# Three score buffers in PSUM, and head outputs beside the scores

### Which function is being tuned?

```python
def attn(x, w_qkv, w_out):                    # x: (4, 4096, 1024) f32
    q, k, v = to_heads(split(x @ w_qkv))      # 16 heads of 64
    q, k = rope(q), rope(k)                   # q * cos + rotate_half(q) * sin
    scores = q @ k.T / sqrt(64)
    mask = (i >= j) & (i - j < 512)           # causal, window of 512
    return softmax(where(mask, scores, min)) @ v @ w_out

def ffn(x, W_r, W_k, W_v, mu_r, mu_k):
    x_prev = shift_by_one_token(x)
    xr = mu_r * x + (1 - mu_r) * x_prev
    xk = mu_k * x + (1 - mu_k) * x_prev
    return sigmoid(xr @ W_r.T) * (square(relu(xk @ W_k.T)) @ W_v.T)

x = x + layernorm(attn(layernorm(x), w_qkv, w_out))
x = x + layernorm(ffn(layernorm(x), W_r, W_k, W_v, mu_r, mu_k))
```

### What does the change do?

There are three score buffers of two banks each (0 to 5) from the sixth head on. A score buffer has 1024 columns, of which the scores use 640: the outputs of the heads now go into columns 640 to 1023 of the same buffers, three pairs of heads to a buffer. A pair of heads is weighted ahead of the scores that go into the same buffer in that slot. The outputs of a tile are evicted in three parts (two, three and three pairs) in place of two halves, with one reciprocal for all 16 heads. The row maximum moves one slot behind the scores in VectorE's order, and the exponential, the transpose DMA and the weighting one slot further as well. The keys' transposes, the spill, the loads and the steps after the attention have other slots, and the FFN has other slots and spreads over five and later eight PSUM banks in place of six.

```diff
--- before.py
+++ after.py
@@ -44,10 +44,10 @@
-MM_SLOT = {"x": -2, "k0": 1, "k1": 2, "q0": 3, "kt": 5, "q1": 6, "v0": 8, "qt": 9, "v1": 11, "ot": 40,
-           "w0": 44, "w1": 47}
-STEP_SLOT = {"xload": -17, "tabload": -21, "stats1": -8, "rstd1": -7, "norm1": -6, "stats2a": 46,
-             "stats2b": 48, "rstd2": 48, "nb2": 49, "apply2": 51, "add2": 52, "spill": 54}
+MM_SLOT = {"x": -3, "k0": 1, "k1": 2, "q0": 3, "kt": 6, "q1": 6, "v0": 8, "qt": 9, "v1": 11, "ot": 40, "w0": 42, "w1":
+    46}
+STEP_SLOT = {"xload": -15, "tabload": -24, "stats1": -8, "rstd1": -7, "norm1": -6, "stats2a": 43, "stats2b": 48, "rstd2":
+    48, "nb2": 48, "apply2": 50, "add2": 52, "spill": 58}
@@ -66,27 +66,28 @@
 S_OFF = 12
-EX_LAG = 2
-PT_LAG = 3
-AV_LAG = 9
-OEV_LAG = 10
+MX_LAG = 1
+PAIRED = 5
+EX_LAG = 3
+PT_LAG = 4
+AV_LAG = 10
 FK0 = 318
 FK0_STEP = 2
 FR0 = 334
-F1 = 349
          ("fr", 7), ("fv", 4), ("fv", 5), ("fv", 6), ("fv", 7)]
-EARLY_SLOT = {"stats3": 54, "rstd3": 56, "norm3": 58, "tx": 60}
-MASK_OFF = 7
-ITEM0 = {1: 319, 2: 341, 3: 366}
-ITEM_STEP = {1: 5, 2: 2, 3: 3}
-ITEM_SLOT = {"ld": -6, "stats3": -1, "rstd3": -1, "norm3": 0, "tx": 3}
-MIX_START = {1: 338, 2: 358, 3: 382}
-MIX_STEP = {1: 3, 2: 4, 3: 3}
+EARLY_SLOT = {"stats3": 54, "rstd3": 56, "norm3": 56, "tx": 63}
+MASK_OFF = 6
+ITEM0 = {1: 318, 2: 341, 3: 366}
+ITEM_STEP = {1: 5, 2: 3, 3: 3}
+ITEM_SLOT = {"ld": -7, "stats3": -2, "rstd3": -2, "norm3": 0, "tx": 3}
+MIX_START = {1: 342, 2: 358, 3: 382}
+MIX_STEP = {1: 3, 2: 5, 3: 3}
 DIF0 = 182
 DIF_STEP = 16
@@ -94,13 +95,15 @@
 DIF_LEAD = 3
 SMIX_LAG = 3
-OUT_LAG = {"ff": 2, "rstd4": 2, "nb4": 2, "t2": 3, "ob": 6, "store": 13, "res": -5}
-WF_SLOT = {"wfk": 306, "wfr": 317, "wfv": 327}
-WF_STEP = 2
+OUT_LAG = {"ff": 2, "rstd4": 2, "nb4": 2, "t2": 3, "ob": 6, "store": 7, "res": -4}
+WF_SLOT = {"wfk": 308, "wfr": 321, "wfv": 329}
+WF_STEP = 1
 CAST0 = 80
 CAST_STEP = 8
-FULL_SLOT = 332
+FULL_SLOT = 334
+
+ALL_SLOT = 346
@@ -164,7 +167,7 @@
-N_LAST = max(max(n for what, n in AT), TS * (NT - 1) + S_OFF + 15 + max(AV_LAG, OEV_LAG)) + 1
+N_LAST = max(max(n for what, n in AT), TS * (NT - 1) + S_OFF + 15 + AV_LAG + MX_LAG) + 1
@@ -200,7 +203,7 @@
                 else:
-                    bank = (6, 7, 0, 1, 2, 3)[count % 6]
+                    bank = (6, 7, 0, 2, 4)[count % 5] if n < ALL_SLOT else (6, 7, 0, 2, 4, 1, 3, 5)[count % 8]
@@ -242,8 +245,38 @@
-def group_no(t, g):
-    return (t - QT0) * 2 + g
+def score_buffer(no):
+
+    return no % 2 if no < PAIRED else no % 3
+
+
+def score_col(no):
+
+    return score_buffer(no) * 1024
+
+
+def last_user(no):
+
+    for before in range(no - 1, max(no - 5, -1), -1):
+        if score_buffer(before) == score_buffer(no):
+            return before
+    return None
+
+
+def weighted_col(t, p):
+
+    return score_col(2 * pair_no(t, p) + 1 + AV_LAG) + 640 + p // 3 * 128
+
+
+def evict_no(t, p):
+
+    return (t - QT0) * 3 + p - 5
+
+
+def evict_at(no):
+
+    t, h = divmod(no - AV_LAG, 16)
+    return evict_no(QT0 + t, h // 2) if no >= AV_LAG and h in (11, 13, 15) else None
@@ -362,13 +395,29 @@
                 bank, uses = MMI[(kind, t)][1:]
                 if uses > 0:
                     pe.wait_ge(S["free%d" % bank], uses)
-                if bank < 4 and uses == HEAD_USES.get(bank, 0):
+                if bank < 6 and uses == HEAD_USES.get(bank, 0):
                     pe.wait_ge(S["mx"], NQ * 16)
+                    if bank % 2 == 1:
+                        pe.wait_ge(S["oev"], NQ * 3)
             def wait_head(pe, bank):
                 if HEAD_USES.get(bank, 0) > 0:
                     pe.wait_ge(S["free%d" % bank], HEAD_USES[bank])
+
+            def wait_scores_read(pe, no):
+
+                last = last_user(no)
+                if last is None:
+                    wait_head(pe, 2 * score_buffer(no))
+                    wait_head(pe, 2 * score_buffer(no) + 1)
+                else:
+                    pe.wait_ge(S["mx"], min(last + 1, NQ * 16))
+                    e = evict_at(last)
+                    if e is None and last >= NQ * 16:
+                        e = evict_at(last - 3)
+                    if e is not None:
+                        pe.wait_ge(S["oev"], e + 1)
@@ -604,15 +653,11 @@
                 if h == 0:
                     pe.wait_ge(empty_sem("kt", t), empty_cnt("kt", t))
                     pe.wait_ge(empty_sem("qt", t), empty_cnt("qt", t))
-                if no >= 2:
-                    pe.wait_ge(S["mx"], no - 1)
+                wait_scores_read(pe, no)
-                    wait_head(pe, 2 * odd + 1)
-                for kb, col, nb in s_pieces(t, odd * 1024):
+                for kb, col, nb in s_pieces(t, score_col(no)):
@@ -620,18 +665,14 @@
             def weighted(pe, t, p):
                 pr = pair_no(t, p)
-                g = p // 4
                 first_kb = 1 if t == QT0 else 0
                 pe.wait_ge(ptsem(pr), 16 * (pr // PR + 1))
                 if p == 0:
                     pe.wait_ge(empty_sem("v1", t), empty_cnt("v1", t))
-                if p % 4 == 0 and group_no(t, g) < 2:
-                    wait_head(pe, 4 + g)
-                if p % 4 == 0 and group_no(t, g) >= 2:
-                    pe.wait_ge(S["oev"], group_no(t, g) - 1)
+                wait_scores_read(pe, 2 * pr + 1 + AV_LAG)
                 for odd in range(2):
                     h = 2 * p + odd
-                    col = 2048 + g * 512 + (h % 8) * 64
+                    col = weighted_col(t, p) + odd * 64
@@ -694,7 +735,7 @@
-                        pe.wait_ge(S["oev"], group_no(t, 1) + 1)
+                        pe.wait_ge(S["oev"], evict_no(t, 7) + 1)
@@ -709,12 +750,12 @@
+                    at = head_at(n, AV_LAG)
+                    if at is not None and at[1] % 2 == 1:
+                        weighted(pe, at[0], at[1] // 2)
                     at = head_at(n, 0)
                     if at is not None:
                         scores(pe, *at)
-                    at = head_at(n, AV_LAG)
-                    if at is not None and at[1] % 2 == 1:
-                        weighted(pe, at[0], at[1] // 2)
@@ -797,12 +838,28 @@
-                col = (h % 2) * 1024
+                col = score_col(no)
                 dst = (no % 4) * 640
                 ve.tensor_tensor_reduce(out=sneg[:, dst + lo:dst + 640], in0=PSf[:, col + lo:col + 640],
                                         in1=mqs[:, mcol + lo:mcol + 640], scale=-0.125, scalar=3e38,
                                         op0=ALU.add, op1=ALU.min,
                                         accum_out=nm[:, (t % 2) * 16 + h:(t % 2) * 16 + h + 1]).then_inc(S["mx"], 1)
+
+            def attended(ve, t, p):
+
+                pr = pair_no(t, p)
+                ve.wait_ge(S["av"], pr + 1)
+                if p == 5:
+                    ve.wait_ge(S["ex"], head_no(t, 15) + 1)
+                    ve.reciprocal(rl[:], rs[:, (t % 2) * 16:(t % 2) * 16 + 16])
+                    ve.drain()
+                    ve.wait_ge(S["mm"], mm_no("ot", t - 1) if t > QT0 else mm_no("v1", 2))
+                first, pairs = p % 3, p // 3 + 1
+                ve.tensor_tensor(bass.AP(onat, first * 128, [[1024, 128], [384, pairs], [64, 2], [1, 64]]),
+                                 bass.AP(PS, weighted_col(t, p) - p // 3 * 128,
+                                         [[4096, 128], [128, pairs], [64, 2], [1, 64]]),
+                                 bass.AP(rl, first * 2, [[16, 128], [6, pairs], [1, 2], [0, 64]]),
+                                 ALU.mult).then_inc(S["oev"], 1)
@@ -938,22 +995,12 @@
-                    at = head_at(n, 0)
+                    at = head_at(n, MX_LAG)
                     if at is not None:
                         row_max(ve, *at)
-                    at = head_at(n, OEV_LAG)
-                    if at is not None and at[1] % 8 == 7:
-                        t, h = at
-                        g = h // 8
-                        ve.wait_ge(S["av"], pair_no(t, h // 2) + 1)
-                        ve.reciprocal(rl[:, g * 8:g * 8 + 8], rs[:, (t % 2) * 16 + 8 * g:(t % 2) * 16 + 8 * g + 8])
-                        ve.drain()
-                        if g == 0:
-                            ve.wait_ge(S["mm"], mm_no("ot", t - 1) if t > QT0 else mm_no("v1", 2))
-                        ve.tensor_tensor(bass.AP(onat, g * 512, [[1024, 128], [64, 8], [1, 64]]),
-                                         bass.AP(PS, 2048 + g * 512, [[4096, 128], [64, 8], [1, 64]]),
-                                         bass.AP(rl, g * 8, [[16, 128], [1, 8], [0, 64]]),
-                                         ALU.mult).then_inc(S["oev"], 1)
+                    at = head_at(n, AV_LAG + MX_LAG)
+                    if at is not None and at[1] in (11, 13, 15):
+                        attended(ve, at[0], at[1] // 2)
@@ -1027,7 +1074,7 @@
                 if h == 0 and t >= QT0 + 2:
-                    sc.wait_ge(S["oev"], group_no(t - 2, 1) + 1)
```

(11 more changed lines are left out.)

### What does the profiler show before the change?

The page is one execution under the profiler, slowest core; times in us unless marked ns, Lnnn a source line. Parts: engine busy times, 40 slices in busy tenths (PEclk is TensorE's granted clock), DMA queues, the critical chain, the costliest instruction groups (busy, mean ns, idle before and its releaser), DMA issues.

```text
span 703.8 us, 15965 instructions; the slowest of 8 cores (699.1 to 703.8 us)
## 1 busy us (share of the span) xinstructions
PE 612.0 (87%) x4680; PEld 325.7 (46%) x4680; DVE 525.9 (75%) x1071; ACT 510.4 (73%) x973; POOL 302.2 (43%) x332
## 2 busy tenths in 40 slices
PE   0968889899898899999999999996798999899992
PEld 0434445455555555545555544543454444344440
DVE  3564588999989988899899999885528848657245
ACT  2225679889889898889989989886884785655731
POOL 3653021431431433744653562450208968667112
PEclk9999999999999999999999999999899999999996
DMA  7999889989879899999999887699894318321502
GB/s 158 164 201 159 149 151 167 158 156 189 155 146 175 150 163 180 165 156 188 153 182 183 142 165 141 133 199 261 183 254 163 131 33 298 120 91 56 184 31 90
DMA packets 202740, 111.22 MB, mean 158 GB/s; under 512 B 181408, under 2 KB 184736, under 8 KB 202272
## 3 DMA queue, kind: packets, MB, share of 16 engines
q1 hardware_dynamic: 197536, 95.52, 63.7%
q0 software_dynamic: 5120, 14.68, 13.7%
HBM read 62.99 MB, written 23.59 MB: 123 GB/s over the span
## 4 chain that ended last, share of the span: by engine, by line
PE 53%; issue 11%; DVE 11%; ACT 7%; DMA 6%; POOL 3%; DVEq 3%; POOLq 2%; SPq 1%; ACTq 0%
PE PS L554 18%; PE PS L753 6%; PE PS L739 6%; PE PS L617 6%; PE PS L708 5%; PE PS L768 5%; DMA wbig<-wqkv 4%; ACT Pn L1034 3%; PE PS L638 3%; DVE sneg L802 3%; PE PS L547 2%; DVE tmpAB L783 2%; DVE tmpAB L780 2%; POOLq L1177 1%; DMA tmpAB<-x2spill 1%
## 5 line engine op out<-in xcount | busy, mean ns | idle before, releaser
L802 DVE CUSTOM_DVE_ANT_0 sneg<-PS,mqs 128x640 f32<-128x640 f32 (+1 forms) x272 | 215.7, 813 | 60.8 <-PE PS L617 52.7
L1034 ACT ACTIVATE Pn<-sneg,nm 128x640 bf16<-128x640 f32 (+1 forms) x272 | 220.7, 813 | 19.1 <-DVE nm L802 18.9
L1213 POOL TENSOR_TENSOR kqnat<-tmpAB 128x512 bf16<-128x512 f32 x74 | 94.3, 1277 | 262.4 <-DVE tmpAB L783 259.0
L554 PE MATMUL PS<-wbig,xll 128*128 128x512 bf16 x768 | 181.4, 379 | 5.8 <-DVE tmpAB L783 4.0
L617 PE MATMUL PS<-kT,qEO 128*128 128x128 bf16 (+3 forms) x656 | 111.1, 276 | 9.6 <-DVE nm L802 9.5
L554 PEld LDWEIGHTS PS<-wbig,xll 128*128 128x128 bf16 x768 | 69.5, 98 | 82.7 <-issue 11.9
L617 PEld LDWEIGHTS PS<-kT,qEO 128*128 128x128 bf16 x656 | 53.7, 98 | 52.0 <-issue 21.7
L708 PE MATMUL PS<-wout_b,oTs 128*128 128x512 bf16 x272 | 64.2, 378 | 0.3
L638 PE MATMUL PS<-v_nat,PT 128*128 128x64 bf16 x1344 | 61.5, 193 | 0.0
L780 DVE TENSOR_TENSOR tmpAB<-PS,sb_tabs 128x512 f32<-128x512 f32 x74 | 50.8, 686 | 14.3 <-PE PS L567 9.2
L768 PE MATMUL PS<-wbig,xll 128*128 128x512 bf16 x256 | 57.7, 379 | 1.3 <-DVE sneg L928 1.3
(11 more groups left out here) (107 smaller groups left out, 968.6 us busy)
## 6 DMA issues: line engine op xcount, KB each, us to landing
xb<-x_ext SPq DMA_DIRECT2D x20, 512.0 KB, 4.8
x2spill<-xb SPq DMA_DIRECT2D x17, 512.0 KB, 3.2
wbig<-wqkv POOLq DMA_DIRECT2D x12, 512.0 KB, 23.4
wbig<-wff SPq DMA_DIRECT2D x12, 512.0 KB, 6.5
kT<-x2spill SPq DMA_DIRECT2D x9, 512.0 KB, 6.4
out<-kT SPq DMA_DIRECT2D x9, 512.0 KB, 2.9
tmpAB<-x2spill SPq DMA_DIRECT2D x7, 512.0 KB, 7.8
v_nat<-x2spill SPq DMA_DIRECT2D x7, 512.0 KB, 5.8
```

The source lines that it names most:

```text
L554: last = pe.matmul(PSf[:, col:col + 512], xlt_part(t, c * 128, 128), wslice(base, c, lo, 512), start=(c == 0), stop=(c == 7))
L802: ve.tensor_tensor_reduce(out=sneg[:, dst + lo:dst + 640], in0=PSf[:, col + lo:col + 640], in1=mqs[:, mcol + lo:mcol + 640], scale=-0.125, ...
L1034: sc.activation(Pn[:, dst + lo:dst + 640], sneg[:, src + lo:src + 640], AF.Exp, bias=nm[:, hc:hc + 1], scale=-1.0, accum_out=rs[:, hc:hc + ...
L1213: gp.tensor_tensor(dst[:, (i % 2) * 512:(i % 2) * 512 + 512], tmpA[:, toff:toff + 512], tmpB[:, toff:toff + 512], ALU.add).then_inc(S["nat ...
```

### What were the times without the change?

| what | value |
|---|---|
| time, median of 3 | 707.33 us (705.15 to 707.64) |
| the profiled execution's own time | 705.3 us |
| its span, slowest core | 703.8 us (all cores 699.1 to 703.8) |
| TensorE busy | 612.0 us, 87% |
| VectorE busy | 525.9 us, 75% |
| ScalarE busy | 510.4 us, 73% |
| GpSimd busy | 302.2 us, 43% |
| granted TensorE clock, mean of the cores | 0.973 to 0.983 |

### Did it help?

New time over old: 0.9602, so faster.

The changed kernel takes 678.62 us, median of 4 (677.4 to 680.1), against 707.27 us: a ratio of 0.9602, 95% interval 0.9573 to 0.963. In some executions of this kernel and of those further down one die's cores had a lower granted clock and the time was longer; all times and rows are of executions, or cores, without that.

A forecast was written before the change was run, and what follows sets the result against it. The prediction took attention to be bound by three almost equally full engines waiting for one another. From 707.3 us it took 16 us, 1 us a tile over some 16 tiles, with nothing for the FFN: 691 us, range 680 to 704.

The forecast's parts named there:

- the FFN's were put at nothing: In the FFN stage, the new slots were expected to change the time by nothing.
- VectorE running dry behind TensorE's products: Attention: VectorE waits for scores when a product stands between two heads, 28.5 us in 56 waits, about 2 us a tile.
- A third buffer lets most of these waits go: Attention scores: TensorE may be one more head ahead, about a product's length, so most of VectorE's 2 us a tile goes.
- One us a tile over some 16 tiles, 16 us: Attention tiles: about half of VectorE's 2 us of waits a tile was counted as gain, 16 us in all.
- The FFN is TensorE's own work: FFN stage: TensorE's own work fills it, so its new slots were put at nothing.
- Other engines' ceilings: Attention tile: ScalarE's 22.7 us, GpSimd's rotated keys and queries (9.8 us of TensorE's waits), DMA engines' 23.5 us limit the gain.
- Three evictions for two leave VectorE's work equal: Attention head outputs: three evictions for two, with one reciprocal for two, leave VectorE's work about equal.
- The way to slower, late head outputs that stop the scores: Shared score buffers: late transpose DMAs or evictions stop scores; half a microsecond more per tile gives about 715 us; slower 0.12.

### Why was the prediction right in its direction and too small?

The main cause of the measured 28.65 us is that TensorE may run one more head ahead of the row maximum, together with slots (the places of the steps in the order that all engines follow) that let it use this. With nothing but the run-ahead taken back (scores wait again for the row maximum two heads earlier) the kernel took 704.7 us in place of 678.6. With three buffers but the attention's old slots it took 702 to 703 us; with all the new slots but two buffers 709.9 us, more than the 705.6 us of the kernel before beside it. In the late tiles, those behind 250 us, a tile takes 24.3 us with both, 26.1 us with the new slots alone, 25.2 us with the buffer alone and 25.3 us with neither: the run-ahead was worth 1.8 us a tile with the new slots and 0.1 us with the old ones.

- *The attention's moved slots got no price of their own, and the FFN's were put at nothing.* This is the step that failed: the forecast took the third buffer for sufficient, and the buffer with the attention's old slots gained only 3 us. Put back one part at a time on the changed kernel, the keys' transposes cost some 6 us, the output projection's steps some 18 us (one execution), the remaining attention slots some 11 us, and the FFN's slots some 9 us. These do not add up: the three attention parts make some 35 us, and all the attention's slots put back together cost 24 us.
- *What bounds the attention stage: three engines that wait for one another, with VectorE running dry behind TensorE's products, about 2 us a tile.* The waiting was there, its size was read too large: 9.0 of the 28.5 us fall behind 460 us, where the scores run out, and the other 19.5 us are about 1.5 us a tile.
- *A third buffer lets most of these waits go.* With the old slots it did not: TensorE used its lead to arrive early at the keys' transposes, where it then stood 1.3 us for GpSimd's sum of the rotated keys in place of 0.7 us, and at the output projection, where ScalarE's copies hold the banks. The lead was spent in another wait of the same engine. With the new slots VectorE's waits for scores went in the tiles up to 250 us (7.1 us to 2.0 us from 120 to 250 us). In the late tiles they fell from 10.2 to 5.7 us, but VectorE's waits at the input's normalization grew from 3.0 to 7.7 us.
- *One us a tile over some 16 tiles, 16 us.* In the eight late tiles the median fell by 1.0 us, as put; that agreement is partly luck, since VectorE's waits, from which it was worked out, did not shrink there in sum. In the six tiles before them, in which VectorE also does the first FFN steps, it fell by 1.8 us. The whole stretch with scores gave 21.0 us.
- *The FFN is TensorE's own work.* Not all of it: the stretch behind the last scores became 5.0 us shorter. The changed kernel with the FFN's old slots took 8.2 us longer there, with 11.8 us of waits of TensorE in place of 6.0: it stood 4.82 us and 3.00 us for VectorE, and the 16 matmuls behind the second hole ran at a mean granted clock of 0.68. With only the output projection's slots old that stretch takes 195.5 us in place of 187.8: VectorE's mixing for a group stood behind statistics that waited 3.12 us for ScalarE, and TensorE stood 7.32 us in place of 2.15. The FFN's new order of banks is not needed for the gain: the kernel with two buffers and all new slots keeps the old order and has the same 187.8 us.
- *Other engines' ceilings: 23.5 us a tile by the DMA engines' share.* They were not reached: a late tile takes 24.3 us. A share from one core and one window cannot carry a ceiling: with the run-ahead taken back the eight cores show 0.80 to 1.06 between 340 and 380 us.
- *Three evictions for two leave VectorE's work equal.* Right: 1.77 us a tile after 1.78.
- *The way to slower, late head outputs that stop the scores.* It did not show as a loss in the changed kernel: TensorE waits for the row maximum ahead of the weighting, 7.4 us in 14 times between 120 and 500 us, in place of 5.4 us ahead of the scores, and no wait for a transpose DMA or an eviction is listed there. It does exist: with the remaining attention slots put back, TensorE stood 4.0 us for one transpose DMA, and that tile took 30.0 us.

The order of work on one engine decides as much as the buffers do. After the change VectorE still stands ahead of a step whose input is late, with scores ready behind it (order of time; idle time and what ended it in brackets):

```profile
331.29 0.81 DVE L1022 TENSOR_SCALAR xll<-xb,st 128x1024 bf16<-128x1024 f32 x1 [1.05 <-ACT st L1065]
332.01 0.82 DVE L843 CUSTOM_DVE_ANT_0 sneg<-PS,mqs 128x640 f32<-128x640 f32 x1
```

The scores that the second line reads stand in TensorE's order of time:

```profile
329.99 0.44 PE L662 MATMUL PS<-kT,qEO 128*128 128x384 bf16 x3
```

They were done at 329.99 + 0.44 = 330.43 us, and VectorE stood until 331.29 us for ScalarE's reciprocal root. The Trainium skill's page "PSUM — Partial Sum Buffer", section "Engine vs sequencer instructions", calls the queues of ScalarE, VectorE and GpSimd strict FIFO; this case's trace agrees, with these 0.86 us.

Left open: which of the remaining attention slots carries the 11 us. The early FFN transposes are one by a wait of TensorE, up to 1.1 us, until ScalarE has copied them out of their bank; the loads and the spill were not tried apart. The new lags were never put back alone under three buffers. And the 1.0 us of a late tile cannot be read off the waits of one engine, so how it is made up there is not shown.

### What carries over to other kernels?

In this kernel one more buffer was worth only the run-ahead that the producer could use. Follow the producer's order to the next step that waits for someone else, for that is where the lead will be spent. So price a buffer and the order of the steps together, and test each with the other undone; here each alone gave -0.4% and +0.7%, and both together -4.0%. Where all engines are about equally full, look at the period of a tile and at who waits for whom, for busy shares in a window hardly move.

### What did the runs show of the hardware that was not expected?

- The DMA engines' busy share of one core is a poor measure of load. Between 340 and 380 us the cores of the kernel with the run-ahead taken back show 0.80 to 1.06, at the same work; two of them:

```profile
340.00:380.00 40.00, 35.98 (x348) 21.82 (x345) 32.99 (x77) 34.44 (x71) 18.37 (x19) 1.00 1.06 172
340.00:380.00 40.00, 36.00 (x351) 21.91 (x347) 32.99 (x77) 34.43 (x71) 18.47 (x19) 1.00 0.80 163
```

- A hole in TensorE's work cost more than itself: behind 3.00 us of idle time 16 matmuls took 5.30 us, against 3.62 us for 16 at full clock, with a mean granted clock of 0.68 over them.
- VectorE's eviction of 128x256, 128x384 and 128x512 from PSUM took 0.42, 0.55 and 0.69 us, so three evictions in place of two cost 0.14 us a tile.
- VectorE's normalization of the input (128x1024, f32 to bf16) took 1.25 to 1.26 us in five of the seven late tiles of the kernel before, where a sum of GpSimd was under way for over half of it, and 0.81 us in the two in which that sum had ended or was about to.
